# Routed experts taken two by two, with the last 48 inner units on two halves of TensorE's array

## What was changed

Experts are now worked through strictly in pairs on TensorE: `transpose_x`, `up` and `down` each take both experts of a pair. In `up`, the last 48 units of expert 0 go to output partitions 0 to 47 and those of expert 1 to partitions 64 to 111, and passes of the two alternate. In `down`, the product of the last 48 units no longer uses zero padding: it contracts over rows 0 to 47 for expert 0 and rows 64 to 111 for expert 1, 128 output columns at a time, and passes of the two experts alternate. `w2r_sb` holds each expert's 48 rows once and is no longer cleared. The hidden tiles are double-buffered, the tanh and the hidden product take 512 columns for an expert in place of 384, and GpSimd's first round takes its gather indices straight from `slot_token`, unrolled. The slots of a pair are laid out so that the store of y writes four successive rows of `y_rows` from each partition; index arithmetic elsewhere (`spread`, `select_a`, `expert_row`, `f_slot`; not shown) follows from that.

```diff
-        y_sb = [room(0, 4 * H).rearrange("p (i s d) -> p i s d", i=2, s=2) for _ in range(2)]
+        y_sb = [room(0, 4 * H).rearrange("p (s i d) -> p s i d", i=2, s=2) for _ in range(2)]
         xg = [[room(0, 2 * H).rearrange("p (s d) -> p s d", s=2) for _ in range(2)] for _ in range(2)]
-        hid = [room(0, 3 * P) for _ in range(2)]
-        th = [room(0, 3 * P) for _ in range(2)]
+        th = [room(0, 2 * SLOTS) for _ in range(2)]
+        hid = [[room(0, 2 * SLOTS) for _ in range(2)]]
         xg_t = [room(0, HC * SLOTS).rearrange("p (c s) -> p c s", c=HC) for _ in range(2)]
+        hid.append([room(0, 2 * SLOTS) for _ in range(2)])
...
                 for i in range(2):
                     sp.wait_ge(y_done[i], np)
                 sp.dma_start(w2_sb[c][:], w2_main[bass.ds(2 * p, 2), :, :].rearrange("o p d -> p o d")).then_inc(w2_in[c], 16)
-                rest = w2_rest[bass.ds(2 * p, 2), :, :].rearrange("o p d -> p o d")
-                sp.dma_start(w2r_sb[c][0:IR, :, 0, :], rest).then_inc(w2_in[c], 16)
-                sp.dma_start(w2r_sb[c][64:64 + IR, :, 1, :], rest).then_inc(w2_in[c], 16)
+                for i in range(2):
+                    sp.dma_start(w2r_sb[c][64 * i:64 * i + IR, :],
+                                 w2_rest[bass.ds(2 * p + i, 1), :, :].rearrange("o p d -> p (o d)")).then_inc(w2_in[c], 16)
             def store_y(p, c, np):
                 for i in range(2):
                     sp.wait_ge(y_ready[i], np)
-                rows = y_rows[bass.ds(2 * p * SLOTS, 2 * SLOTS), :].rearrange("(o t p) d -> p o t d", o=2, p=P)
-                sp.dma_start(rows, y_sb[c][:]).then_inc(y_stored[c], 16)
+                rows = y_rows[bass.ds(2 * p * SLOTS, 2 * SLOTS), :].rearrange("(p q) d -> p (q d)", p=P)
+                sp.dma_start(rows, y_sb[c].rearrange("p s i d -> p (s i d)")).then_inc(y_stored[c], 16)
...
@@ -432,28 +441,36 @@
             pool.wait_ge(wqk_done, 2)
             pool.memset(extra[:, 2:NT - 2, :], 0.0).then_inc(extra_clear, 1)
-            def gather_x(e, c, i, n):
-                pool.wait_ge(xg_in[c][i], 32 * n)
-                pool.tensor_copy(idx_sb[c][i][:], slot_token[:, :, bass.ds(e, 1)].rearrange("p h o -> p (h o)")).then_inc(idx_ready[c][i], 1)
-                pool.wait_ge(idx_ready[c][i], n + 1)
+            def gather_x(c, i, n, index):
                 pool.wait_ge(xg_t_done[c][i], n)
                 pool.sem_inc(gathers_begun, 1)
                 for h in range(2):
                     pool.indirect_dma_start(xg[c][i][:, h, :], None, xn_rows,
-                                            bass.IndirectOffsetOnAxis(ap=idx_sb[c][i][:, h:h + 1], axis=0)).then_inc(xg_in[c][i], 16)
+                                            bass.IndirectOffsetOnAxis(ap=index(h), axis=0)).then_inc(xg_in[c][i], 16)
+            def indices_of(e, c, i, n):
...
             def experts(r):
                 pool.wait_ge(xn_stored, 16 * GROUPS)
                 pool.wait_ge(slots_ready, r + 1)
                 pool.sem_inc(gathers_begun, 1)
-                def four(j):
+                if isinstance(r, int):
+                    for e in range(E):
+                        gather_x(e // 2 % 2, e % 2, e // 4, lambda h: slot_token[:, h, e:e + 1])
+                    return
+                with pool.Fori(0, E // 4) as j:
                     for c in range(2):
                         for i in range(2):
-                            gather_x(4 * j + 2 * c + i, c, i, r * (E // 4) + j)
...
-            def expert(c, i, n, m):
-                act.wait_ge(xg_t_done[c][i], m + 1)
-                act.wait_ge(up_done[i], n)
-                act.copy(xg_t[i][:].rearrange("p c s -> p (c s)"), bank[i][:]).then_inc(xg_t_ready[i], 1)
-                act.wait_ge(up_done[i], n + 1)
-                act.wait_ge(hid_ready[i], n)
-                act.activation(th[i][:], bank[2 + i][:, 0:3 * P], ACT.Tanh, scale=0.5).then_inc(th_ready[i], 1)
+            def copy_x(c, n, m):
+                for i in range(2):
+                    act.wait_ge(xg_t_done[c][i], m + 1)
+                    act.wait_ge(up_done[i], n)
+                    act.copy(xg_t[i][:].rearrange("p c s -> p (c s)"), bank[i][:]).then_inc(xg_t_ready[i], 1)
+            def hidden_tanh(n):
+                for i in range(2):
+                    act.wait_ge(up_done[i], n + 1)
+                    act.wait_ge(hid_ready[i], n)
+                    act.activation(th[i][:], bank[2 + i][:], ACT.Tanh, scale=0.5).then_inc(th_ready[i], 1)
             def experts(r):
-                def four(j):
-                    for c in range(2):
-                        for i in range(2):
-                            expert(c, i, r * (E // 2) + 2 * j + c, r * (E // 4) + j)
-                repeat(act, r, E // 4, four)
+                n0, m0 = r * (E // 2), r * (E // 4)
+                def two(j):
+                    hidden_tanh(n0 + 2 * j)
+                    copy_x(1, n0 + 2 * j + 1, m0 + j)
+                    hidden_tanh(n0 + 2 * j + 1)
+                    copy_x(0, n0 + 2 * j + 2, m0 + j + 1)
+                copy_x(0, n0, m0)
+                repeat(act, r, E // 4 - 1, two)
+                hidden_tanh(n0 + E // 2 - 2)
+                copy_x(1, n0 + E // 2 - 1, m0 + E // 4 - 1)
+                hidden_tanh(n0 + E // 2 - 1)
...
-            def hidden(i, n):
-                dve.wait_ge(th_ready[i], n + 1)
-                dve.wait_ge(y_done[i], n)
-                dve.scalar_tensor_tensor(out=hid[i][:], in0=th[i][:], scalar=1.0, in1=bank[2 + i][:, 0:3 * P],
-                                         op0=ALU.add, op1=ALU.mult).then_inc(hid_ready[i], 1)
-            def y_evac(c, i, n, m):
-                dve.wait_ge(y_done[i], n + 1)
-                dve.wait_ge(y_stored[c], 16 * m)
-                dve.tensor_copy(y_sb[c][:, i, :, :].rearrange("p s d -> p (s d)"), bank[4 + i][:]).then_inc(y_ready[i], 1)
+            def hidden(c, n):
+                for i in range(2):
+                    dve.wait_ge(th_ready[i], n + 1)
+                    if not isinstance(n, int) or n:
+                        dve.wait_ge(y_done[i], n - 1)
+                    dve.scalar_tensor_tensor(out=hid[c][i][:], in0=th[i][:], scalar=1.0, in1=bank[2 + i][:],
+                                             op0=ALU.add, op1=ALU.mult).then_inc(hid_ready[i], 1)
+            def y_evac(c, n, m):
+                for i in range(2):
+                    dve.wait_ge(y_done[i], n + 1)
+                    dve.wait_ge(y_stored[c], 16 * m)
+                    dve.tensor_copy(y_sb[c][:, :, i, :], bank[4 + i][:].rearrange("p (s d) -> p s d", s=2)).then_inc(y_ready[i], 1)
             def finish(r, t, part):
...
                         if u:
                             finish(r, t, 0)
-                        hidden(1, n0 + 2 * t + u)
-                        y_evac(u, 0, n0 + 2 * t + u, m0 + t)
                         if not (isinstance(t, int) and t == NT - 1 and u == 1):
-                            hidden(0, n0 + 2 * t + u + 1)
-                        y_evac(u, 1, n0 + 2 * t + u, m0 + t)
+                            hidden(1 - u, n0 + 2 * t + u + 1)
+                        y_evac(u, n0 + 2 * t + u, m0 + t)
                     finish(r, t, 1)
...
-                pe.wait_ge(xg_in[c][i], 32 * (m + 1))
-                pe.wait_ge(xg_t_ready[i], n)
+            def transpose_x(c, n, m):
+                for i in range(2):
+                    pe.wait_ge(xg_in[c][i], 32 * (m + 1))
+                    pe.wait_ge(xg_t_ready[i], n)
+                    for h in range(2):
+                        for k in range(HC):
+                            ins = pe.transpose(bank[i][:, k * SLOTS + h * P:k * SLOTS + (h + 1) * P],
+                                               xg[c][i][:, h, k * P:(k + 1) * P], ident[:])
+                    ins.then_inc(xg_t_done[c][i], 1)
+            def up(c, n, m):
+                pe.wait_ge(w1_in[c], 16 * (m + 1))
+                for i in range(2):
+                    pe.wait_ge(xg_t_ready[i], n + 1)
+                    pe.wait_ge(hid_ready[i], n)
+                    for k in range(HC):
+                        pe.matmul(bank[2 + i][:, 0:SLOTS], w1_sb[c][:, i, k, 0:P], xg_t[i][:, k, :], start=k == 0, stop=k == HC - 1)
                 for h in range(2):
                     for k in range(HC):
-                        ins = pe.transpose(bank[i][:, k * SLOTS + h * P:k * SLOTS + (h + 1) * P],
-                                           xg[c][i][:, h, k * P:(k + 1) * P], ident[:])
-                ins.then_inc(xg_t_done[c][i], 1)
-            def up(c, i, n, m):
-                pe.wait_ge(w1_in[c], 16 * (m + 1))
-                pe.wait_ge(xg_t_ready[i], n + 1)
-                pe.wait_ge(hid_ready[i], n)
-                for k in range(HC):
-                    pe.matmul(bank[2 + i][:, 0:SLOTS], w1_sb[c][:, i, k, 0:P], xg_t[i][:, k, :], start=k == 0, stop=k == HC - 1)
-                for k in range(HC):
```

(154 more changed lines are left out.)

## The program it belongs to

```python
h = _silu(jnp.einsum('th,eih->tei', x, experts_w1))      # (E, I, H) = (64, 176, 256)
y = jnp.einsum('tei,ehi->teh', h, experts_w2)
routed_out = jnp.einsum('teh,te->th', y, combine)
```

## The kernel as it stood

| | |
|---|---|
| Time of the kernel, median of three runs | 469.71 us |
| Span of the profiled execution | 468.2 us |
| TensorE matmuls busy | 400.5 us, 86% of the span |
| TensorE weight loads busy | 324.8 us, 69% |
| VectorE busy | 282.0 us, 60% |
| GpSimd busy | 263.2 us, 56% |
| ScalarE busy | 155.5 us, 33% |
| DMA traffic | 81.13 MB, mean 173 GB/s |
| 120 to 300 us of the span (experts): TensorE matmuls busy | 60.00 us of every 60 |
| the same stretch: VectorE, GpSimd, ScalarE busy | 32 to 34, 34 to 35, 17 us of every 60 |
| the same stretch: granted TensorE clock, DMA busy share | 1.00, 0.81 |

### Profiler output for the unedited kernel

How to read it: one execution, slowest core, us unless ns; L and a number is a source line. 1 busy time by engine, 2 the same in 40 slices (tenths; PEclk the granted TensorE clock), 3 DMA queues, 4 the chain that set the end, 5 groups by cost and what they waited for, 6 DMA issues and landing times.

```text
span 468.2 us, 8583 instructions
## 1 busy us (share of the span) xinstructions
PE 400.5 (86%) x2385; PEld 324.8 (69%) x2385; DVE 282.0 (60%) x934; ACT 155.5 (33%) x308; POOL 263.2 (56%) x353
## 2 busy tenths in 40 slices
PE   0986679999999999999999999995999998899020
PEld 0975567777777777777877777774888877687010
DVE  6599961465555656475554545453189677668436
ACT  2658722222233222222332222234344433422000
POOL 4523326666555555555555555502777777777772
PEclk9997998999999999999999999999899999989655
DMA  8560003688878787787878787742333433433341
GB/s 274 206 196 12 2 24 94 214 251 259 261 235 267 237 264 236 245 263 232 264 233 276 225 262 246 212 132 70 110 95 92 124 112 89 123 109 101 107 121 59
DMA packets 59894, 81.13 MB, mean 173 GB/s; under 512 B 6656, under 2 KB 52448, under 8 KB 59872
## 3 DMA queue, kind: packets, MB, share of 16 engines
q1 hardware_dynamic: 48416, 50.38, 34.5%
q0 software_dynamic: 10752, 29.37, 21.4%
q10 hardware_dynamic: 704, 1.12, 0.7%
HBM read 59.87 MB, written 20.97 MB: 173 GB/s over the span
## 4 chain that ended last, share of the span: by engine, by line
PE 61%; POOL 13%; issue 11%; DVE 8%; DMA 4%; ACT 1%; POOLq 0%; DVEq 0%; ACTq 0%
PE bank L1176 12%; PE bank L1189 12%; PE bank L1190 12%; POOL space_a L502 12%; PE bank L1165 8%; PE bank L1179 8%; DMA space_a<-y_rows,yi_sb 2%; PE bank L1271 2%; DVE space_b L963 2%; PE bank L1112 2%; PE bank L1091 1%; DVE space_b L741 1%; DVE space_a L743 1%; PE bank L1122 1%; PE bank L1280 1%
## 5 line engine op out<-in xcount | busy, mean ns | idle before, releaser
L443 POOL DMA_INDIRECT space_a<-xn_rows,idx_sb x128 | 122.9, 960 | 97.2 <-PE bank L1165 61.0
L502 POOL DMA_INDIRECT space_a<-y_rows,yi_sb x96 | 101.1, 1054 | 33.9 <-issue 26.8
L577 ACT ACTIVATE space_a<-bank 128x384 f32<-128x384 f32 x64 | 31.4, 490 | 165.8 <-PE bank L1179 165.8
L795 DVE COPY space_a<-bank 128x512 f32<-128x512 f32 x64 | 44.2, 690 | 60.6 <-PE bank L1190 59.9
L1189 PE MATMUL bank<-w_sb,space_a 128*128 128x256 f32 x256 | 76.5, 381 | 0.0
L1190 PE MATMUL bank<-w2r_sb,space_a 128*128 128x256 f32 x256 | 76.2, 379 | 0.0
L1176 PE MATMUL bank<-space_a,w_sb 128*128 128x256 f32 x256 | 66.2, 381 | 0.7 <-issue 0.7
L788 DVE SCALAR_TENSOR_TENSOR space_a<-space_a,bank 128x384 f32<-128x384 f32 x64 | 35.3, 551 | 45.8 <-ACT space_a L577 43.2
L1176 PEld LDWEIGHTS bank<-space_a,w_sb 128*128 128x128 f32 x256 | 48.7, 191 | 7.4 <-issue 0.9
L1190 PEld LDWEIGHTS bank<-w2r_sb,space_a 128*128 128x128 f32 x256 | 48.7, 190 | 6.5
L963 DVE SCALAR_TENSOR_TENSOR space_b<-space_a,wk_sb,space_b 128x256 f32<-128x256 f32 x92 | 38.6, 478 | 15.9 <-DMA space_a<-y_rows,yi_sb 15.8
(11 more groups left out here) (146 smaller groups left out, 494.1 us busy)
## 6 DMA issues: line engine op xcount, KB each, us to landing
y_rows<-space_a SPq DMA_DIRECT2D x32, 512.0 KB, 4.2
w_sb<-in_w_t SPq DMA_DIRECT2D x32, 352.0 KB, 4.8
w_sb<-in_w_main SPq DMA_DIRECT2D x32, 256.0 KB, 2.9
w2r_sb<-in_w_rest SPq DMA_DIRECT2D x64, 96.0 KB, 3.2
x_all<-in_x_rows SPq DMA_DIRECT2D x4, 512.0 KB, 9.1
xn_rows<-xn_all SPq DMA_DIRECT2D x4, 512.0 KB, 3.1
space_a<-xn_rows,idx_sb POOLq DMA_INDIRECT x128, 3.9
out_rows<-space_b SPq DMA_DIRECT2D x8, 256.0 KB, 2.2
```

What stands on the lines that cost most here:

```text
L443: pool.indirect_dma_start(xg[c][i][:, h, :], None, xn_rows, bass.IndirectOffsetOnAxis(ap=idx_sb[c][i][:, h:h + 1], axis=0)).then_inc(xg_in ...
L502: pool.indirect_dma_start(yg[i][:, s, k, :], None, y_rows, bass.IndirectOffsetOnAxis(ap=yi_sb[i][:, s, k:k + 1], axis=0)).then_inc(yg_in[i ...
L795: dve.tensor_copy(y_sb[c][:, i, :, :].rearrange("p s d -> p (s d)"), bank[4 + i][:]).then_inc(y_ready[i], 1)
```

## On the chip

Faster: a run takes 4.1% less time than it did.

The kernel takes 449.82 us (median of four runs, 448.95 to 451.69) against 470.13 us for the kernel before in the same comparison: ratio 0.9588, 95% interval 0.9553 to 0.9622, or 20 us less. The span of the profiled execution is 447.0 us, before 468.2.

The account below looks back on a forecast made before the run. TensorE's unbroken matmuls bound the expert stage: two experts 1.73 + 1.0 + 1.18 + 1.73 + 1.16 = 6.8 us against 7.51, 0.7 less, 32 times, 22 us, with perhaps 2 us lost at the ends: 449 us, range 442 to 473.

Parts of the forecast that it names:

- TensorE alone counts in the stage: Expert stage: TensorE is never idle, 3.75 us per expert, so only its own time counts; other work seems to fit into 6.8 us.
- Two row halves overlap: Down products of the last 48 units: 16 passes of 128 columns on two row halves overlap, taking about 1.0 us.
- The run on row halves costs 1.16 us with leaving it: Down products of the last 48 units, two experts: 16 passes about 1.0 us, leaving the halved array about 0.16 more.
- The change replaces the last term.: Expert stage: of five terms only the padded down products of the last 48 units, 1.73 us for two experts, are replaced.
- Two us lost at the ends: Ends of the expert stage: starting with two experts' gathers and ending with two evacuations costs perhaps 2 us.
- Loads taking turns: Rival, halved down products: weight loads take turns, 16 passes cost 1.8 us, two experts 7.7, kernel near 478 us; slower 0.24.

## Looking back

### Why the prediction was right, and where it was not

The main cause of the measured 20 us is that TensorE, which sets the pace of the expert stage without a gap, now needs 6.77 us for two experts in place of 7.51. The forecast of 449 us rested on 6.8 us and was met, but the terms under that sum were off in both directions: the transposes came out 0.16 us below their term, the run on row halves with the leaving 0.12 above. That these cancel to 0.03 us is luck.

**TensorE alone counts in the stage.** Held. In the changed kernel and in four variants of it, the time of two experts in the middle of the stage is the plain sum of TensorE's passes: its matmuls were busy 185.00 of the 185 us from 100 to 285 us. Larger tanh and hidden tiles, gathers, loads and stores stayed hidden.

**Two row halves overlap.** Held. The down products of the last 48 units fell for two experts from 1.73 to 1.09 us. With these products put back to zero-padded passes over the whole array, and all else as changed, the kernel took 461.95 us, so the halves are worth 12 us. With the same 16 passes given expert by expert, so that neighbours share a row half, the run took 1.64 us and the kernel 465.22 us: it is the overlap that pays, and it needs the two halves in turns.

**The run on row halves costs 1.16 us with leaving it.** Too little: it measured 1.09 us, and the product behind it 0.19 us more than its 1.73, 1.28 in all. That takes 4 us from the forecast gain.

**"The change replaces the last term."** This step failed. The forecast said that the change replaces only the padded down products, the last of five terms. The change also gives the narrow up products of both experts as one run, where before each expert had its own between full-array work. The forecast's sum did take the shorter narrow run (1.0 us, against 1.14 before) but kept the transposes at 1.18; they measured 1.02, since one of two changes back to the full array went away. Four transposes take 0.59 us and eight take 1.02, that is 0.107 each and 0.16 for every change back; 8 narrow passes take 0.57 and 16 take 1.01, that is 0.055 each and 0.13 for every start. So 0.29 of the 0.74 us saved on two experts, two fifths, come from joining runs and not from the new halves. Cutting the narrow up passes into two runs again, one behind each expert's wide up product, made two experts 0.3 us longer and the kernel 461.36 us, against 449.6 for the changed kernel beside it (10 us by the passes, 2 in the profiled execution at the start of the stage). The Trainium skill, "TensorEngine Tiling (Array Packing)", Key Properties, says that changing the tiling mode, and not merely the tile, drains the engine. The trace agrees in that each change has a price, 0.13 us (narrow up products) or 0.20 (row halves) to enter and 0.16 to 0.19 us to leave, while the change of half at every pass within a run has none: 16 passes in turns take 1.09 us, 0.068 each with the entry.

**Two us lost at the ends.** Right in kind, too small: about 3 us. The first up products begin 1.7 us later because both experts of the first pair must be gathered, the last down products wait 0.87 us for the evacuation of the pair before, and two evacuations instead of one follow the last pass.

**Loads taking turns (the way to a slower kernel, 478 us).** The forecast's main rival was that the 16 short passes wait for their weight loads, one load after the other. (Its own terms add up to 7.4 us for two experts, 7.6 with the leaving, and not to 7.7, so to some 470 to 475 us.) It did not come. Sixteen loads of 128 columns to alternating row halves take 0.97 us, which puts their starts 0.052 us apart on average (0.97 less one load's 0.187, over 15), where passes that each load the whole array, in the router products of the kernel before, came every 0.113. That does not prove that two loads run at the same instant, but they no longer set the pace: halving their number, with 256-column passes, left the run at 1.06 us and the kernel at 448.57 us. The Trainium skill, "TensorE: Matmul & The Clock Gate", The mechanism, says that loads overlap passes in flight only when the row group differs. The measurement differs on the "only": on the whole array, eight down products of 256 columns take 1.73 us, 0.216 each, though their eight weight loads, of 128 columns each, are busy 1.60 us of that time. Within one row half the loads kept up as well: with the experts one after the other most of the 16 passes followed at 0.11 us, close to half of a 256-column pass's 0.216.

### What to carry to other kernels

When an engine runs without gaps, a short contraction can share its array with another one on the other rows, and the two must alternate in the stream: the same passes without turns lost three quarters of the gain. Each stretch on a divided array has a price of its own, here 0.3 to 0.4 us to enter and leave, so gather the divided work of several tiles into one run; that was two fifths of the gain here. Price the entry and the exit separately from the passes, from runs of two lengths on the same array.

### What the runs showed of the hardware that was not expected

The granted clock fell after the expert stage of the changed kernel, to the lower of the two levels (0.50, 1.2 GHz), where before it stayed at the upper. Columns: stretch, its length, busy time and number of instructions of TensorE's matmuls, its weight loads, VectorE, ScalarE and GpSimd, granted clock, DMA share and GB/s. First the changed kernel:

```profile
294.00:297.00 3.00, 0.56 (x11) 0.37 (x8) 2.37 (x12) 0.00 (x0) 0.00 (x0) 1.00 0.16 60
297.00:299.00 2.00, 0.63 (x4) 0.42 (x4) 0.94 (x10) 0.95 (x3) 0.00 (x0) 0.84 0.57 223
299.00:303.00 4.00, 3.88 (x9) 3.17 (x10) 0.00 (x0) 1.10 (x4) 2.25 (x3) 0.50 0.12 35
```

Then the kernel before, in the stretches that answer to them:

```profile
315.00:317.60 2.60, 1.00 (x5) 0.54 (x3) 1.53 (x9) 0.00 (x0) 0.00 (x0) 1.00 0.00 0
317.60:319.30 1.70, 0.63 (x4) 0.42 (x4) 1.19 (x12) 0.98 (x3) 0.00 (x0) 1.00 0.91 301
319.30:323.00 3.70, 3.61 (x17) 3.20 (x18) 0.00 (x0) 1.60 (x4) 0.19 (x1) 1.00 0.05 12
```

TensorE had stood idle for 2.82 us before its first transposes of the final stage, before the change for 1.66. The eight passes that follow the transposes took 3.78 us in place of 2.00. No cost shows in the whole: the final stage, whose chain goes through GpSimd's gathers, lasted 151.1 us against 151.5.
